# The normalized block of the first layer norm, written by GpSimd instead of VectorE

## What was changed

GpSimd goes on, after the columns of a block are done, to write the normalized block itself with one two-step operation over 128 x 1024 (subtract the mean, multiply by the inverse deviation, f32 in, bf16 out). VectorE's operation of the same shape is gone from its program. The waits of the transposing DMA and of the next load of x are now on GpSimd's semaphore. The block is written at the place of the columns, one step earlier in program order than VectorE's was.

```diff
--- before.py
+++ after.py
@@ -389,11 +389,10 @@
             d_tw = sem("d_tw")
             g_tw = sem("g_tw")
             d_tp = [sem("d_tp0"), sem("d_tp1")]
-            g_ln = sem("g_ln")
+            g_xn = sem("g_xn")
             d_xr = [sem(f"d_xr{i}") for i in range(8)]
             d_st = [sem(f"d_st{i}") for i in range(8)]
             a_st = sem("a_st")
-            v_xn = sem("v_xn")
             p_zs = sem("p_zs")
             p_zv = sem("p_zv")
             p_zg = sem("p_zg")
@@ -488,7 +487,7 @@
 
             def a_turn(e, u):
                 t, s = divmod(u, 4)
-                e.wait_ge(v_xn, u + 1)
+                e.wait_ge(g_xn, u + 1)
                 if u:
                     e.wait_ge(d_tp[(u - 1) % 2], 16 * ((u - 1) // 2 + 1))
                 if t >= 2:
@@ -498,7 +497,7 @@
                                       in_=xn_bf[u % 2][:]).then_inc(d_tp[u % 2], 16)
 
             def a_row(e, u):
-                e.wait_ge(v_xn, u - 1)
+                e.wait_ge(g_xn, u - 1)
                 e.dma_start(out=x_sb[u % 2][:], in_=ap["x"][u * 128:(u + 1) * 128, :]) \
                     .then_inc(d_x[u % 2], 16)
 
@@ -583,7 +582,9 @@
                     i = e.tensor_scalar(out=r_, in0=w_, scalar1=1.5, scalar2=r_,
                                         op0=ALU.add, op1=ALU.mult)
                     e.drain()
-                e.drain().then_inc(g_ln, 1)
+                e.tensor_scalar(out=xn_bf[u % 2][:], in0=x_sb[u % 2][:], scalar1=m_,
+                                scalar2=r_, op0=ALU.subtract, op1=ALU.mult) \
+                    .then_inc(g_xn, 1)
 
             def ag_tw(e, t):
                 e.wait_ge(d_tw, 16 * (t + 1))
@@ -610,13 +611,6 @@
                         ag_tw(e, t + 1)
 
 
-            def av_xn(e, u):
-                q = lnc[:, 8 * (u % 4):8 * (u % 4) + 8]
-                e.wait_ge(g_ln, u + 1)
-                e.tensor_scalar(out=xn_bf[u % 2][:], in0=x_sb[u % 2][:],
-                                scalar1=q[:, 2:3], scalar2=q[:, 4:5],
-                                op0=ALU.subtract, op1=ALU.mult).then_inc(v_xn, 1)
-
             def av_pw(e, t):
                 e.wait_ge(a_zs, t + 1)
                 for d in range(3):
@@ -734,17 +728,12 @@
                 for g in range(-3, NG + 5):
                     t, oc = divmod(g, 8)
                     tail = 1 <= t <= NT
-                    if g == -3:
-                        for u in range(4):
-                            av_xn(e, u)
                     if 0 <= g + 1 < NG:
                         av_r(e, g + 1)
                     if 0 <= g + 2 < NG:
                         av_conv(e, g + 2)
                     if 0 <= g < NG:
                         av_scan(e, g)
-                    if oc <= 3 and 0 <= t and t + 1 < NT:
-                        av_xn(e, 4 * (t + 1) + oc)
                     if tail and oc in (1, 2):
                         av_u(e, t - 1, 4 * (oc - 1))
                         av_u(e, t - 1, 4 * (oc - 1) + 1)
```

## The computation

```python
h = _layernorm(x, axis=-1) * (1 + ca) + sa
x = x + ga * attn(h)      # in_proj, causal conv of width 4, cos/sin features,
                          # a weighted cumulative sum over the tokens, gate, out_proj
h = _layernorm(x, axis=-1) * (1 + cb) + sb
x = x + gb * ffn(h)       # two linear layers with quantized weights and activations
...
def _layernorm(x, axis=-1, eps=1e-5):
    m = jnp.mean(x, axis=axis, keepdims=True)
    v = jnp.var(x, axis=axis, keepdims=True)
    return (x - m) / jnp.sqrt(v + eps)
```

## Where the time went without the edit

| | before |
|---|---|
| three timed runs, us | 2601.32, 2748.73, 2780.2 |
| the profiled execution's own time, us | 2601.53 |
| its span, slowest of 8 cores, us | 2600.0 (cores 2592.3 to 2600.0) |
| PE / DVE / ACT / POOL busy, us | 2058.8 / 1953.7 / 1389.7 / 804.1 |
| chain that ended last, by engine | PE 58%, DVE 16%, DVEq 7%, DMA 6%, ACT 4% |
| scan L697, DVE, x64, mean | 4458 ns |
| column operation L580, POOL, x64, mean | 2218 ns |
| column operation L583, POOL, x64, mean | 1128 ns |

### Its profile

One profiled execution on the slowest core, in us unless ns is written; L12 is line 12 of the kernel. 1 busy time (PEld: TensorE's weight loads), 2 busy tenths in 40 slices (PEclk: granted clock), 3 DMA queues, 4 the chain that ended last, 5 costly groups with the idle time before them and its releaser, 6 DMA issues.

```text
span 2600.0 us, 30707 instructions; the slowest of 8 cores (2592.3 to 2600.0 us)
## 1 busy us (share of the span) xinstructions
PE 2058.8 (79%) x8370; PEld 883.4 (34%) x8370; DVE 1953.7 (75%) x2060; ACT 1389.7 (53%) x1550; POOL 804.1 (31%) x1538
## 2 busy tenths in 40 slices
PE   5827778878788887978897500279999999999998
PEld 0202333434333343433333200034444444444443
DVE  0236888898989989898999249877777777777773
ACT  0026787787878778687785144534333333333331
POOL 0014425152342514225000000144444444444441
PEclk9768888989898998989998655679999999999999
DMA  9731203122040322203012377123343333333432
GB/s 243 252 100 30 57 13 84 59 68 76 22 101 29 83 65 66 78 22 86 33 45 70 107 229 241 53 51 80 82 102 75 86 96 78 87 92 77 97 74 61
DMA packets 254889, 224.46 MB, mean 86 GB/s; under 512 B 206408, under 2 KB 206537, under 8 KB 250494
## 3 DMA queue, kind: packets, MB, share of 16 engines
q1 hardware_dynamic: 251662, 211.08, 30.4%
q0 software_dynamic: 3056, 11.40, 2.0%
HBM read 144.12 MB, written 33.57 MB: 68 GB/s over the span
## 4 chain that ended last, share of the span: by engine, by line
PE 58%; DVE 16%; DVEq 7%; DMA 6%; issue 5%; ACT 4%; ACTq 2%; SPq 1%; POOLq 1%; POOL 0%
PE psO L1492 17%; PE psH L1477 17%; PE psZg L935 5%; DVE So L697 5%; PE psX L990 4%; PE psQ L967 4%; DVE SC L685 2%; DMA wst<-w1T 2%; PE psX L980 2%; PE psZv L918 2%; DVE cv L663 2%; PE psZg L927 2%; DVEq L667 2%; DVEq L1148 2%; DMA wmh<-wmod 1%
## 5 line engine op out<-in xcount | busy, mean ns | idle before, releaser
L1477 PE MATMUL psH<-w1q,q1f 128*128 128x512 bf16 x2048 | 454.9, 383 | 61.8 <-ACTq L1453 33.9
L1492 PE MATMUL psO<-w2q,q2f 128*128 128x512 bf16 x2048 | 448.7, 380 | 7.0 <-DMA q2f<-q2h 7.0
L1451 ACT ACTIVATE h_act<-psH 128x1024 bf16<-128x1024 f32 x128 | 131.0, 1023 | 535.7 <-DVEq L1373 530.9
L1477 PEld LDWEIGHTS psH<-w1q,q1f 128*128 128x128 bf16 x2048 | 201.7, 99 | 309.8 <-issue 72.9
L697 DVE TENSOR_TENSOR_SCAN So<-mask,psm 128x2063 bf16<-128x2063 bf16 x64 | 285.3, 4458 | 13.2 <-issue 13.1
L1492 PEld LDWEIGHTS psO<-w2q,q2f 128*128 128x128 bf16 x2048 | 200.9, 98 | 249.6 <-issue 9.4
L967 PE MATMUL psQ<-sq,gs_sb 128*32 128x512 bf16 x512 | 174.7, 503 | 125.7 <-ACT sq L853 125.7
L935 PE MATMUL psZg<-zg,dg 128*128 128x512 f32 x512 | 247.8, 628 | 9.9 <-POOLq L549 9.7
L545 POOL COPY zv<-halo 128x3 f32<-128x3 f32 x64 | 20.4, 319 | 716.3 <-ACT zg L807 715.9
L1369 DVE SCALAR_TENSOR_TENSOR psH<-psH,cB,b1B 128x1024 f32<-128x1024 f32 x128 | 165.2, 1290 | 36.6 <-PE psH L1477 28.1
L1377 DVE TENSOR_REDUCE cB<-h_act 128x1 f32<-128x1024 bf16 x128 | 156.1, 1220 | 24.4 <-issue 24.4
(11 more groups left out here) (193 smaller groups left out, 3424.5 us busy)
## 6 DMA issues: line engine op xcount, KB each, us to landing
wmh<-wmod SPq DMA_DIRECT2D x16, 1536.0 KB, 32.0
x_sb<-x SPq DMA_DIRECT2D x32, 512.0 KB, 4.9
dg<-gdiag SPq DMA_DIRECT2D x64, 256.0 KB, 3.6
xr<-x SPq DMA_DIRECT2D x64, 256.0 KB, 7.6
xmid<-xr SPq DMA_DIRECT2D x64, 256.0 KB, 3.1
wst<-w1T SPq DMA_DIRECT2D x16, 1024.0 KB, 6.5
wst<-w2T SPq DMA_DIRECT2D x16, 1024.0 KB, 5.5
x_sb<-xmid SPq DMA_DIRECT2D x16, 512.0 KB, 3.2
```

Source lines behind the costliest of these rows:

```text
L1477: i = e.matmul(ph, q1f[:, fc * 128:(fc + 1) * 128], w1q[:, fc * FF + n0:fc * FF + n0 + 512], start=(fc == 0), stop=(fc == 7))
L1492: i = e.matmul(ph, q2f[:, fc * 128:(fc + 1) * 128], w2q[:, fc * D + nn * 512:fc * D + (nn + 1) * 512], start=(fc == 0), stop=(fc == 31))
```

## Expected

The chain was taken as TensorE and ScalarE where the output projection runs, VectorE in a tile's later groups, all waiting on four blocks at the start. 2601.5 - 5.7 + 7 + 7 gave about 2610 us, range 2594 to 2645.

## Measured

The kernel needs nearly the same time, 0.5% more.

The changed kernel takes 2613.55 us (median of six runs, 2612.01 to 2615.62), the kernel before 2601.32 us; the ratio is 1.005 with a 95% interval of 1.0035 to 1.0065. Some runs are disturbed, in which one half of the chip runs at a lower clock and is some per cent slower (2748.73 and 2780.2 us of the kernel before); every time and ratio from here on is of the undisturbed runs alone, and a ratio compares with runs of before from the same session. The change costs 12 us.

What follows compares the result with a forecast made beforehand.

Steps and rivals of the forecast that it cites:

- The start: Ahead of the first group the chip waits for four blocks, each 2.4 us longer on GpSimd; about three show, +7 us.
- The length: GpSimd's normalization of a 1024-element block was put at 3.2 us, from a 512-element one-column operation of 1.615 us.
- The saving: In seven first-stage groups where VectorE is the chain, its 0.81 us normalization goes away, giving back 5.7 us.
- The interference: GpSimd's operation and VectorE's scan share a way into SBUF; 1 us in each of seven VectorE-bound groups, +7 us.
- The strongest way to the other side: GpSimd always yields, the start hides behind the loads, and only the 5.7 us saving remains, giving 2596 us.

## Afterwards

### Why the prediction was right in its total and wrong in two of its terms

The forecast was 2610 us in a range of 2594 to 2645 us, slower by 8.5 us; measured were 2613.55 us, slower by 12 us. That the total came so near is in part luck. Two of its three terms, a saving of 5.7 us and an interference of 7 us, were wrong and made up for each other, and a loss in the first tile was not in it. The main cause of the measured loss is the start: four blocks are normalized one after the other while the rest of the chip waits, and GpSimd takes 3.81 us for each where VectorE took 0.81 us. With those four back on VectorE and the other 28 on GpSimd the kernel took 2597.8 us, 0.9993 of before; with only those four on GpSimd it took 2612.0 us, 1.0039 of before.

- **The start, forecast +7 us, "about three of the four show".** Right in its path and nearly in its size, though each operation is longer than was put in. The first scan started 7.8 us later on the mean of the cores. On the chain ahead of it stand three normalizations of 3.8 us where two of 0.82 us stood. With only the four blocks of the start on GpSimd, the first scan came 9.4 us later.
- **The length, estimated as 3.2 us from a 512-element operation of 1.6 us.** Too low: 3.81 us with no scan in its way, 4.59 us on the mean, 7.98 us behind a scan.
- **The saving, forecast -5.7 us, "that gives back 7 x 0.81".** This step failed: the change gave back nothing at that place. From the first group of the fifth tile to the next, scan to scan, the kernel before takes 17.35 us and the changed one 17.36 us. VectorE lost the 0.81 us that it saved when its next product waited 0.73 us behind GpSimd. In a kernel in which no engine writes the last 24 blocks the step did fall by 0.69 us, to 16.66 us, and the following one rose from 19.32 to 20.14 us. The chain of waits showed VectorE at this place, but in the next step VectorE then waits 1.13 us for TensorE, which doesn't move when VectorE is early. Over the whole stage that kernel stood only 0.5 us ahead of one with the same 24 blocks on GpSimd.
- **The interference, forecast +7 us over seven tiles.** Failed in its size and place. The mechanism is there (the 7.98 us and the 0.73 us), but beyond cancelling the saving it cost nothing: over 44 groups the distance from before stayed between 14.0 and 15.9 us, and with the first eight blocks on VectorE and 24 on GpSimd the kernel took 2601.2 us, 1.0009 of before.
- **What the forecast left out.** The first tile lost another 7.0 us in four groups. No output projection runs in it, so its steps were short (16.2 to 18.8 us in the first three) and became 19.7 to 20.3 us. Two limits meet there: GpSimd's own work of 20.1 to 20.5 us a step, and SyncE's queue, where the load of the convolution's diagonals stands behind the transposing DMA that waits for the block. With that load issued first the convolution started 4.5 us earlier and the steps stayed 20 us long, now on GpSimd alone. With the first four blocks on VectorE this loss was 5.6 us, and by the third tile 4.2 us of it were given back on the mean of the cores. In the changed kernel only 1.1 us were, and on six of its eight cores the step after scan 9 kept the 22.1 us that it takes in the kernel before; with the first four on VectorE it took 19.0 to 19.1 us on five cores. Why is open.
- **The strongest way to the other side, 2596 us with the start hidden behind the loads.** The start wasn't hidden: the two x buffers are reloaded only when a block is written, so each late block moves the next load too. On the changed kernel's chain the load of x at 179.08 us follows GpSimd's normalization, which ran from 173.74 to 177.57 us.

What stays open: why the kernel before takes 21.6 us in one step of its seventh tile, where the changed one takes 18.9 us, which returns 2.9 us. It isn't tied to the change alone. The step after the second scan of a tile takes 18.3 to 20.2 us in most tiles and 21.2 to 22.3 us in some, and which ones differs by kernel. It is long in the second tile in most of them. In the seventh it is long before and with only the first four blocks on GpSimd; in the sixth on most cores with eight blocks on VectorE, and also with the other 24 written by no engine; in the fifth on seven cores with only the first four on GpSimd. One such step is 2 to 3 us, so differences of this size between these kernels aren't put down here to the operation that was moved.

### What to carry to other kernels

Before work is moved to a slower engine with idle time, count how often it stands alone on the chain: at the start of this pipeline three of four blocks counted in full, and four of 32 blocks made 10 of the 12 us. A gain read from one step of the chain of waits is worth only what the next step's limit leaves of it. And look at what stands behind a wait in an in-order DMA queue: writing the block a few microseconds later still, behind two small copies, held back an unrelated load and made the kernel 7.3% slower.

### What the runs showed of the hardware

- GpSimd's subtract-and-multiply with two column operands over 128 x 1024, f32 to bf16, takes 3.81 us; VectorE's takes 0.81 us. In the second stage GpSimd's addition of two f32 tensors of 128 x 1024 takes 2.35 us, so of these two the form with one tensor and two columns is the slower one.
- The wait between the two engines goes both ways: GpSimd's operation grew from 3.81 to 7.98 us behind a scan of 4.46 us, and VectorE's product from 1.23 to 1.96 us behind GpSimd. Of the 256 operations on the eight cores 184 took 3.81 or 3.82 us and 41 took 7.98 us. In each of these 41 cases the product was done 1.54 us before GpSimd's operation ended: GpSimd waited nearly the whole scan, VectorE only 0.73 us.
- A TensorE that had waited for a load ran the same eight convolution matmuls in 6.42 us, with a granted clock of 0.57 in that stretch, most of it at the lower of its two levels (1.2 GHz); where they took 3.70 us, it was 1.00 (2.4 GHz). It had been idle for 3.20 us before. Over the profiled execution with these waits (the normalization one step later) the granted clock was 0.868 to 0.874 on the cores, against 0.893 to 0.896 before.
